# First two edge blocks of a graph network prepared by sides, with block 0's first layer in two halves

### Which function is being tuned?

```python
xn = layernorm(x)                                   # x: 10000 x 512
feat = concat(xn[src], xn[dst], edge_attr)          # 5000 edges, 512 + 512 + 64
h = mish(feat @ W1 + b1)                            # 512
messages = mish(h @ W2 + b2)
agg = segment_sum(messages, dst)
u = mish(concat(xn, agg) @ W3 + b3)
y = xn + u @ W4 + b4
x = x + layernorm(y) * gamma + beta
# then a small Runge-Kutta integration over 10000 steps is added, from layernorm(x)[0]
```

### Which lines change?

Blocks 0 and 1 get their statistics, factors, normalisation and transposes for the source side first and then for the destination side. Block 0's layer 1 is done in two halves of its contraction: the source rows' products for all four output tiles first, then the destination rows', the attributes' and the bias. Block 1's preparation is placed between the four output tiles of the second half. Transfers are ordered anew: W1's attribute part and b1 right after W1, W2 (into a buffer of its own), attributes and small constants after the first gathers, the constants of the small integration after the fill; the fill of the table has two parts of 5 and 15 pieces (before: 4, 8 and 8). The first gathers come ahead of some memsets, and GpSimd computes the low part of W2 and both parts of W3.

```diff
+            piece_load(W1_SRC)
+            piece_load(W1_DST)
+            for at in (0, DE):
+                sp.dma_start(staged_attr[at:at + DE, :], W1[2 * D:2 * D + DE, :]).then_inc(s["w1_attr_in"], 16)
+            for at in (DE, BIAS_LO):
+                sp.dma_start(staged_b1[at:at + 1, :], row(b1)).then_inc(s["w1_attr_in"], 16)
+
+            for side in range(2):
+                sp.wait_ge(s[FIRST_IN[side][0]], 16 * (S - 1))
+                sp.wait_ge(s[FIRST_IN[side][1]], 16)
+            sp.wait_ge(s["split_lo"], PIECE_LO[W1_SRC])
+            piece_load(W2_ALL)
...
+            sp.wait_ge(s["split_lo"], PIECE_LO[W1_DST])
+            piece_load(W3_ALL)
...
-            sp.wait_ge(s["smalls_in"], 16 * SMALLS)
-            fill(0, FILL_ENDS[0])
...
+            sp.wait_ge(s["smalls_in"], 16 * SMALLS)
+            sp.wait_ge(s["dst_in"], 16 * S)
+            fill(0, FILL_ENDS[0])
+            attr_loads(2)
             sp.wait_ge(s["dst_in"], 16 * S * 2)
             fill(FILL_ENDS[0], FILL_ENDS[1])
-            attr_loads(2)
-            sp.wait_ge(s["dst_in"], 16 * S * 3)
-            fill(FILL_ENDS[1], FILL_ENDS[2])
+            small_ffn()
...
-                    indices(i + 2)
                     gather(i + 2, 0)
+                if first:
+                    gather(i + 2, 1)
+                    pool.wait_ge(s["table_filled"], 16 * FILLS)
                 wait_apart(pool, s["sumrow_made"], i)
                 scatter(i - 1, 0, first, last)
                 if last:
                     row_factors()
-                if ahead:
+                if ahead and not first:
                     gather(i + 2, 1)
                 for q in range(1, S):
                     scatter(i - 1, q, last=last)
...
             pool.wait_ge(s["idx_in"], 32)
-            indices(0, first=True)
             gather(0, 0, first=True)
             gather(0, 1, first=True)
-            for i in (1, 2):
-                indices(i)
-                gather(i, 0)
-                gather(i, 1)
-            pool.wait_ge(s["src_in"], 16 * S * 3)
-            pool.wait_ge(s["dst_in"], 16 * S * 3)
+            nc.gpsimd.memset(W1l[DE:128, 2 * KD, :].bitcast(f32), 0.0).then_inc(s["bias_rows"], 1)
+            nc.gpsimd.memset(fTl[DE:128, 2 * KD, :].bitcast(f32), 1.0).then_inc(s["bias_rows"], 1)
+            pool.wait_ge(s["bias_rows"], 2)
+            nc.gpsimd.memset(blocks[:, :], 0.0).then_inc(s["o_set"], 1)
+            nc.gpsimd.memset(groups_before[:, :], 0.0).then_inc(s["o_set"], 1)
+            nc.gpsimd.memset(fW2[:, :], 0.0).then_inc(s["o_set"], 1)
+            nc.gpsimd.memset(V[:, :], 0.0).then_inc(s["o_set"], 1)
+            nc.gpsimd.memset(hq[:, :], 0.0).then_inc(s["o_set"], 1)
+            gather(1, 0)
+            gather(1, 1)
+            pool.wait_ge(s["split_hi"], PIECE_HI[W2_ALL])
+            nc.gpsimd.tensor_tensor(W2l[:, :, :], w2_staging[:, :, :], W2h[:, :, :].bitcast(f32),
+                                    ALU.subtract).then_inc(s["w23_lo"], 1)
+            gather(2, 0)
+            gather(2, 1)
+            pool.wait_ge(s[PIECE_IN[W3_ALL][0]], PIECE_IN[W3_ALL][1])
+            nc.gpsimd.tensor_copy(W3h[:, :, :], zsum[:, :, :]).then_inc(s["w3_hi"], 1)
+            pool.wait_ge(s["w3_hi"], 1)
+            nc.gpsimd.tensor_tensor(W3l[:, :, :], zsum[:, :, :], W3h[:, :, :].bitcast(f32),
+                                    ALU.subtract).then_inc(s["w23_lo"], 1)
+            pool.wait_ge(s["src_in"], 16 * S * 2)
+            pool.wait_ge(s["dst_in"], 16 * S * 2)
...
-            edge_weights(0)
-            edge_weights(1)
+            edge_weights(W1_SRC)
+            edge_weights(W1_DST)
+            side_rstd(0, 0)
+            side_norm(0, 0)
+            for g in range(S):
+                group(0, g, first=True)
             attr_weights()
-            rows_rstd(0)
-            rows_norm(0, 0)
-            rows_norm(0, 1)
-            for g in range(NT):
+            side_rstd(0, 1)
+            side_norm(0, 1)
+            for g in range(S, NT):
                 group(0, g, first=True)
-            edge_weights(3)
-            edge_weights(4)
-            act.wait_ge(s["split_lo"], PIECE_LO[4])
-            layer1(0, first=True)
-            window(0, z=False)
+            edge_weights(W2_ALL)
+            side_rstd(1, 0)
+            exp(0, 0, first=True)
+            factor(0, 0)
+            side_norm(1, 0)
+            high(0, 0, h1h)
+            exp(1, 1, first=True)
+            factor(1, 1)
+            group(1, 0)
+            group(1, 1)
+            high(1, 1, h1h)
+            side_rstd(1, 1)
+            exp(2, 2)
+            factor(2, 2)
+            side_norm(1, 1)
+            group(1, 2)
+            group(1, 3)
+            high(2, 2, h1h)
+            exp(3, 3)
+            factor(3, 3)
+            group(1, 4)
+            high(3, 3, h1h)
+            for g in range(S + 1, 2 * S):
+                group(1, g)
             act.wait_ge(s["smalls_in"], 16 * SMALLS)
...
+            def side_stats(i, side):
+                for a in range(side * S, (side + 1) * S):
+                    if i == 0 and a % S == 0:
+                        dve.wait_ge(s[FIRST_IN[side][0]], 16 * (S - 1))
+                    elif i == 0 and a % S == S - 1:
+                        dve.wait_ge(s[FIRST_IN[side][1]], 16)
+                    elif a % S == 0:
+                        dve.wait_ge(s[("src_in", "dst_in")[side]], 16 * S)
+                    nc.vector.bn_stats(e_stats[:, a, :], rows[:, a, :]).then_inc(s["stats_done"], 1)
+                dve.wait_ge(s["stats_done"], S * (2 * i + side + 1))
+                for a in range(side * S, (side + 1) * S):
+                    nc.vector.bn_aggr(e_mv[:, a, :], e_stats[:, a, :]).then_inc(s["aggr_done"], 1)
+
+            def side_factors(i, side):
+                at = slice(side * S, (side + 1) * S)
+                dve.wait_ge(s["aggr_done"], S * (2 * i + side + 1))
+                dve.wait_ge(s["ln_guess"], 2 * (2 * i + side) + 2)
+                refine((e_var[:, at], e_rstd[:, at], e_sq[:, at]), e_mv[:, at, 1], "newton", 6 * (2 * i + side))
+                nc.vector.scalar_tensor_tensor(e_shift[:, at], e_mv[:, at, 0], -1.0, e_rstd[:, at], ALU.mult,
+                                               ALU.mult).then_inc(s["newton"], 1)
+                for a in (side * S + 2, side * S + 3):
+                    nc.vector.tensor_scalar(rows[:, a, :], rows[:, a, :], e_mv[:, a, 0:1], e_rstd[:, a:a + 1],
+                                            ALU.subtract, ALU.mult).then_inc(s["rows_normed_dve"], 1)
...
-            edge_weights(0)
-            edge_weights(1)
-            rows_stats(0, 0)
-            rows_stats(0, 1)
+            edge_weights(W1_SRC)
+            side_stats(0, 0)
+            side_factors(0, 0)
+            for g in range(S):
+                group(0, g, first=True)
+            side_stats(0, 1)
             dve.wait_ge(s["bias_rows"], 2)
             attr_weights()
-            rows_stats(0, 2)
-            rows_stats(0, 3)
-            rows_aggregate(0)
-            rows_factors(0)
-            rows_norm(0, 0)
-            rows_norm(0, 1)
-            for g in range(NT):
+            side_factors(0, 1)
+            edge_weights(W1_DST)
+            for g in range(S, NT):
                 group(0, g, first=True)
-            edge_weights(3)
-            edge_weights(4)
-            layer1(0, seg=False, first=True)
-            window(0, z=False)
+            side_stats(1, 0)
+            side_factors(1, 0)
+            message1(0, 0, first=True)
+            low(0, 0, h1h, h1l)
+            side_stats(1, 1)
+            message1(1, 1, first=True)
+            group(1, 0)
+            group(1, 1)
+            low(1, 1, h1h, h1l)
+            side_factors(1, 1)
+            message1(2, 2)
+            group(1, 2)
+            group(1, 3)
+            low(2, 2, h1h, h1l)
+            message1(3, 3)
+            group(1, 4)
+            low(3, 3, h1h, h1l)
+            for g in range(S + 1, 2 * S):
+                group(1, g)
             layer2(0, z=False)
             layer1(1)
             window(1, first=True)
-            layer2(1)
+            layer2(1, z=False)
+            for q in range(S):
+                row0_add(0, q, first=(q == 0))
...
+            def first_layer1():
+                pe.wait_ge(s["group_lo"], S)
+                pe.wait_ge(s["split_lo"], PIECE_LO[W1_SRC])
+                for m in range(KD):
+                    cols = slice(m * 128, (m + 1) * 128)
+                    for n, (k, l, r) in enumerate((k, l, r) for k in range(KD) for l, r in ((W1h, fTh), (W1h, fTl), (W1l, fTh))):
+                        nc.tensor.matmul(banks[m][:, 0:R], l[:, k, cols], r[:, k, :], start=(n == 0), stop=False)
+                    if m == 2:
+                        for g in range(S, 2 * S):
+                            group(0, g, first=True)
+                group(0, 2 * S, first=True)
+                pe.wait_ge(s["group_lo"], 2 * S)
```

(78 more changed lines are left out.)

124 lines of the change are left out of this document (65 added, 59 removed).

### Where does the old version spend its time?

How to read it: one execution, slowest core, us unless ns; L and a number is a source line. 1 busy time by engine, 2 the same in 40 slices (tenths; PEclk the granted TensorE clock), 3 DMA queues, 4 the chain that set the end, 5 groups by cost and what they waited for, 6 DMA issues and landing times.

```text
span 1220.7 us, 18875 instructions
## 1 busy us (share of the span) xinstructions
PE 1138.5 (93%) x5343; PEld 911.8 (75%) x5343; DVE 821.1 (67%) x1636; ACT 852.1 (70%) x1372; POOL 618.8 (51%) x741
## 2 busy tenths in 40 slices
PE   0769999999999999999779999999999999999996
PEld 0658888888888888877434688888888888888884
DVE  3547767677675766556538576777777777677767
ACT  2557768587776867755337678887787887878772
POOL 5330523424244241212201468787787877878776
PEclk9979999999999999999669999999999999999998
DMA  8898424334142341163330645666665565666424
GB/s 215 251 337 312 94 46 82 77 58 93 31 95 60 69 96 27 26 144 70 59 82 1 164 111 142 159 175 155 175 176 148 141 172 160 177 171 161 130 78 138
DMA packets 86283, 154.42 MB, mean 126 GB/s; under 512 B 45592, under 2 KB 48862, under 8 KB 78605
## 3 DMA queue, kind: packets, MB, share of 16 engines
q1 hardware_dynamic: 51676, 122.96, 36.3%
q0 software_dynamic: 34560, 30.90, 12.5%
HBM read 100.68 MB, written 52.97 MB: 126 GB/s over the span
## 4 chain that ended last, share of the span: by engine, by line
PE 88%; DVE 4%; ACT 3%; POOL 2%; issue 2%; DMA 1%; DVEq 0%; POOLq 0%; ACTq 0%
PE bank L1741 34%; PE bank L1783 18%; PE bank L2026 18%; PE bank L1745 6%; PE bank L2022 3%; PE bank L2078 1%; PE bank L1977 1%; PE bank L1968 1%; POOL rows L712 1%; DMA rows<-in_x_dram,dst_cur 1%; PE bank L1809 1%; PE bank L1870 1%; PE bank L1810 1%; PE bank L1958 1%; DVE e_stats L1190 1%
## 5 line engine op out<-in xcount | busy, mean ns | idle before, releaser
L722 POOL DMA_INDIRECT message_sums<-zsum,sum_row_i x36 | 73.9, 2051 | 205.0 <-DMA message_sums<-zsum,sum_row_i 153.1
L1783 PE MATMUL bank<-fTh,W1h 128*128 128x500 f32 x360 | 139.6, 388 | 2.0 <-DVE fTl L1215 2.0
L1741 PE MATMUL bank<-W4h,uTh 128*125 128x512 f32 x320 | 132.6, 414 | 0.0
L2026 PE MATMUL bank<-xTh,W3ah 128*128 128x500 f32 x320 | 131.8, 412 | 0.0
L828 POOL TENSOR_TENSOR xnb<-xraw,b_bc 125x512 f32<-125x512 f32 x80 | 103.9, 1298 | 48.7 <-DVE Pex L1576 48.7
L1741 PE MATMUL bank<-W4h,uTl 128*125 128x512 f32 x320 | 126.9, 396 | 0.0
L1741 PE MATMUL bank<-W4l,uTh 128*125 128x512 f32 x320 | 126.7, 396 | 0.0
L2026 PE MATMUL bank<-xTh,W3al 128*128 128x500 f32 x320 | 126.2, 394 | 0.0
L2026 PE MATMUL bank<-xTl,W3ah 128*128 128x500 f32 x320 | 125.5, 392 | 0.0
L1783 PE MATMUL bank<-fTh,W1l 128*128 128x500 f32 x320 | 124.6, 389 | 0.0
L1783 PE MATMUL bank<-fTl,W1h 128*128 128x500 f32 x320 | 124.4, 389 | 0.0
(11 more groups left out here) (291 smaller groups left out, 3205.4 us busy)
## 6 DMA issues: line engine op xcount, KB each, us to landing
message_sums<-b_bc SPq DMA_DIRECT2D x20, 1024.0 KB, 11.1
xraw<-in_x_dram SPq DMA_DIRECT2D x40, 448.0 KB
agg<-message_sums SPq DMA_DIRECT2D x20, 896.0 KB
ob<-in_x_dram SPq DMA_DIRECT2D x20, 896.0 KB
out_dram<-ob SPq DMA_DIRECT2D x19, 896.0 KB
steps_in<-sums_by_time SPq DMA_DIRECT2D x60, 62.5 KB
attr<-in_edge_attr_dram SPq DMA_DIRECT2D x20, 125.0 KB
drow_i<-in_dst_dram SPq DMA_DIRECT2D x10, 244.1 KB
```

Of the source, the lines that this page charges most:

```text
L722: nc.gpsimd.indirect_dma_start(message_sums[:, :], bass.IndirectOffsetOnAxis(ap=(sum_row_last if last else sum_row_i)[:, q:q + 1], axis=0) ...
L1741: op = nc.tensor.matmul(to, l, r, start=(m == 0), stop=(m == len(passes) - 1))
L1783: op = nc.tensor.matmul(banks[m][:, 0:R], l, r, start=(n == 0), stop=(n == len(passes) - 1))
L2026: op = nc.tensor.matmul(banks[m][:, 0:R], l, r, start=False, stop=(n == len(passes) - 1))
```

### How fast was the old version?

| what | value |
|---|---|
| time, median of 3 | 1218.67 us (1218.18 to 1219.19) |
| profiled execution | 1222.47 us, its span 1220.7 us |
| PE busy | 1138.5 us (93%) |
| ACT, DVE, POOL busy | 852.1, 821.1, 618.8 us |
| chain that ended last: PE, DVE, ACT, POOL | 88%, 4%, 3%, 2% |

### Did it help?

The edit saved 0.99% of the run time.

The changed kernel takes 1207.2 us (median of 6 executions, 1205.65 to 1213.22) against 1218.99 us for the kernel before (6 executions, 1218.18 to 1222.64): ratio 0.9901, interval 0.9881 to 0.9921. It is 11.8 us faster; the forecast was 20.6 us less, 1198 us. The measured 1207.2 us lies 0.2 us above the forecast's upper bound of 1207.

The account below looks back on a forecast made before the run. The prediction took the matrix engine to be bound by preparation ahead of layer 2 of block 0; starting that at 63 instead of 83.6 us moves everything behind by 20.6 us, giving 1198 us, between 1190 and 1207 us with 80% confidence.

Parts of the forecast that it names:

- held there by preparation and not by its own work: Ahead of layer 2 of block 0: TensorE waits for preparation; layer 2 would start at about 63 us, against 83.59.
- the source rows at 14 us: Start of block 0: with gathers some 1.5 us earlier, source rows are there at about 14 us, against 22.37.
- the forecast 35.5: Layer 1 of block 0: second half starts at about 35.5 us, after the first half's 11 us and the destination transposes.
- the forecast 22: Layer 1 of block 0: the first half, on the source rows, starts at about 22 us.
- the rest of the way: Block 0: second half from 35.5 to near 49.5 us, then ScalarE and VectorE set the pace to layer 2 at 63.
- Everything behind shifts by that difference: Behind the start of layer 2 of block 0: all later work moves forward by the same 20.6 us.
- the crowded fill: Table fill, 15 of 20 pieces after block 2's gathers: late rows could stall VectorE before block 2's layer 1, costing some microseconds.
- Its other way out: Fill and GpSimd's splits delay block 3's rows and the scatters over 20 us: about 1223 us; slower by over 0.2%, 0.03.
- Clock and splits: Ahead of layer 2 of block 0: no gain in granted clock, 0.50 before; GpSimd's splits end earlier than their users need.

### Why was the prediction half right?

**What earned the gain was as forecast.** The main cause of the 11.8 us is that layer 2 of block 0 starts 12.5 us earlier (71.05 against 83.59 us), and that this reaches the end: layer 1 of block 3 starts 12.7 us earlier, that of the last block 12.6. The forecast said that TensorE was held there by preparation and not by its own work. With block 1's statistics, normalisation and transposes put back behind block 0's tiles, and the halves kept, TensorE stood 10.5 us for normalised rows, layer 2 began at 79.4 us and the kernel took 1217.04 us (ratio 0.9973). With layer 1 whole again and the placement kept, layer 2 began at 75.19 us and the kernel took 1209.7 us (0.9923, against 0.9901 for the changed kernel; the intervals overlap). So most of the gain is the placement, which gives VectorE the statistics to do while ScalarE has its exponentials; the halves add the smaller part, some 2.7 us by the times. The kernel with both undone and the loads as changed wasn't run, so what the new order of the loads earns by itself is not shown.

**The mis-sized term is the source rows at 14 us.** They were there at 20.3 us, 6.3 us late; the first half's products then began 0.41 to 0.58 us apart for seven products instead of 0.23 (36 products in 9.81 us, where 36 at full pace need 8.17), which cost another 1.6 us. The second half began at 43.5 us instead of the forecast 35.5, and layer 2 at 71.05 instead of 63: these 8.05 us are in size nearly all of the 8.8 us that the kernel is short of its 20.6. Some 2 us of them belong to this one execution: in two kernels that differ only behind this point the rows came at 19.8 and 19.9 us, the 36 products took 8.4 us, and layer 2's first product was at 68.7 and 68.9 us where it was at 70.7 here. The forecast moved the gathers up by what their issue gained, 1.5 us (it was 1.25), took the attributes and W2 out of their way, and overlooked that W1's second part, its attribute part and b1 now stood beside the source rows instead. Holding just these back until the source rows were in brought the rows to 13.8 us, and then the first half began at 22.8 us, close to the forecast 22. The Trainium skill ("DMA: Bandwidth & Descriptors", section "Issuing engines are not separate DMA queues") says that DMAs started by different engines run on the same 16 DMA engines and interleave; the two landings, 20.3 and 13.8 us, agree.

**That the rest of the way fits is in part luck.** From the second half to layer 2 the forecast had 27.5 us, and 27.2 came (to the first product). But it had 14 us for the second half and 13.5 us for what follows; measured were 19.6 us (43.5 to 63.1) and 7.6 us. The second half was drawn out by block 1's transposes between its tiles, before which TensorE waited 2.6 us for normalised rows; with these behind layer 1 the second half took 13.0 us. Only the sum was right.

**The early rows alone were no way to the forecast either.** In the kernel with the rows at 13.8 us the second half began 4.6 us earlier, at 38.9 us; but b1 came at 26.9 us, block 1's destination rows were the next to be waited for (until 54.6 us), and layer 2 began at 71.0 us all the same. Behind it VectorE waited 9.07 us for block 0's scatters, block 3 began 7.4 us later than in the changed kernel, and the time was 1216.49 us. So here the new order of loads chose which load was waited for, and gained nothing.

**"Everything behind shifts by that difference" held by a hair.** It is true from 71 us. But the four scatters of block 0 come one after the other, some 10 us each, behind the end of the table's fill at about 128 us, and VectorE may write block 1's row numbers only after the fourth. Before, the fourth scatter began at 159.99 us and, if it took the 8.75 us that it takes now, ended near 169 us, so that the row numbers were written without a wait at 176.75 us; now VectorE waited 3.9 us, until 167.69 us. TensorE didn't feel that yet: from layer 2 of block 0 to layer 1 of block 3 it is 115.8 us, 116.0 before and 115.6 with a separate tile for block 0's row numbers. With GpSimd's subtraction for W2 moved back, layer 2 began at 68.36 us, VectorE stood 10.4 us there, TensorE 6.4 us, and layer 1 of block 3 began 6 us later than in the changed kernel; with the separate tile as well, the wait was gone and it began 8.2 us earlier, at 184.65 us, the kernel at 1206.54 us instead of 1211.05 (the intervals of their ratios overlap). By these two runs the fill and the scatters would have taken back a good part of a start at 63 us; no run had a start as early. So rows at 14 us alone would hardly have brought the 1198 us; that is an estimate from these runs. The forecast did fear the crowded fill, but through late rows for layer 1 of block 2, which started 13.1 us earlier, undelayed. Its other way out, a loss of over 20 us, didn't come near.

**Clock and splits were as forecast.** The granted clock ahead of layer 2 was 0.50 in both kernels, that is 1.2 of 2.4 GHz, behind a stretch in which TensorE had waited (4.6 us in all between 64 and 71 us of the changed kernel); layer 2's first twelve products took 3.72 us (4.21 before, 2.78 at full clock). GpSimd's splits were in time for their users (W2's low part ended at 50.9 us, W3's at 79.4), though not free for VectorE: W2's cost 0.75 us at the start of layer 2, as the last section shows.

**What stays open.** Two of the six timed executions of the change took 1211.7 and 1213.2 us. That these are the ones in which the scatters hold VectorE longer is suggested by two things: the two profiled executions with waits of 10.4 and 10.6 us took 1211.4 and 1212.4 us, and with the separate tile no execution of ten took over 1209.2. But the slow executions of the change themselves have no profile, so it is not shown. The profiled executions also differ by 4 us behind layer 1 of the last block, together with the granted clock between 560 and 680 us, which blurs every comparison of medians below 0.3%. Why is open, and also whether the separate tile has a part in it: both profiles with it had the longer end, and of the eight others only that of the kernel before. So no run here says what the kernel would gain from rows at 14 us, no wait for b1 and no wait for scatters together.

### What carries over to other kernels?

When a stage is bound by preparation, put the next block's preparation into the gaps that the present one leaves on each engine: here that was worth 8.8 us against some 2.7 for splitting the products. When an early stage is to move forward by tens of microseconds, list beforehand what keeps its old time (here the fill, and a chain of scatters that share one tile of row numbers) and how much slack it has, 176.75 against some 169 us here, as it bounds the gain. Count also how long the issuing engine needs for what stands ahead in its queue: with twelve pieces of the fill issued early instead of five, SyncE was done with all twenty no earlier (112.8 against 112.9 us). When transfers are reordered, price the rows that are waited for by all bytes asked for ahead of and beside them, whichever engine asks, and not by the moment of issue alone; here 1.3 MB beside them meant rows at 20.3 instead of 13.8 us.

### What did the runs show of the hardware?

A tiny instruction of VectorE or GpSimd can be held until a large one of the other engine ends. In the timeline of the changed kernel:

```profile
9.42 2.29 DVE L1208 TENSOR_TENSOR W1l<-tmp,W1h 128x2048 fp32r<-128x2048 f32 x1 [6.21 <-ACT W1h L853]
9.65 2.10 POOL L703 COPY dst_cur<-dst_all 125x4 int32<-125x4 int32 x1
...
46.25 4.64 POOL L770 TENSOR_TENSOR W2l<-w_staging,W2h 128x2048 fp32r<-128x2048 f32 x1 [0.27 <-ACT W2h L853]
...
48.53 2.38 DVE L1224 TENSOR_SCALAR e_var<-e_mv 125x4 f32<-125x4 f32 x1 [0.68 <-ACT e_rstd L884]
```

The 125x4 operation of VectorE began at 48.53 and ended at 50.91 us, just when GpSimd's subtraction did (50.89); with that subtraction moved away it took 0.17 us. The other way round, GpSimd's 125x4 copy ended at 11.75 us with VectorE's subtraction (11.71); the same copy takes 0.18 us at 39.37. The Trainium skill ("SBUF — State Buffer", section "🔬 SBUF: two separate sides") describes the ports that VectorE and GpSimd share as an exclusive lock, which an instruction of GpSimd, or one of VectorE in a two-port mode or (against a GpSimd instruction that reads SBUF) with two inputs in SBUF, gets for its whole length, so that the other fully blocks; these two pairs agree.

Not every instruction of VectorE was held. During the same subtraction, which began at 46.25 us, the rest of block 1's statistics (four in 2.46 us, as long as elsewhere) and its aggregates (0.38 us) ran at their usual pace. And moving the subtraction away moved the collision: in the kernel with W2's low part later it ran from 59.49 to 64.06 us, and there it held another instruction of VectorE, one with two inputs in SBUF, that takes 0.68 us at 65.87:

```profile
61.88 2.73 DVE L1320 TENSOR_TENSOR h1l<-tmp,h1h 128x500 fp32r<-128x500 f32 x1
```

So work that is handed to GpSimd because it is idle can hold VectorE until it ends, and this matters when a wait of TensorE hangs on VectorE then. Here it was cheap: of the 2.2 us, 0.75 us showed at the start of layer 2.

Gathers of rows moved fewer bytes in the same time than plain transfers: between 12 and 20 us of the changed kernel, with the gathers' queue taking 89% of the DMA engines' time, they moved 169 GB/s, against 342 GB/s between 68 and 72 us, when the queue with the fill took 75%. And a scatter that adds into the table took 9 to 12 us from one issue to the next here (11.6, 9.4 and 10.0 us), so that four in a row are a chain of about 40 us, and the row numbers in their tile stay in use for as long. SyncE, for its part, needed 33.9 us to issue fifteen pieces of the fill of 1 MB each, 2.3 us apiece, while the DMA engines were busy with them.
